# Half of the next query projection in the seam of a block, its weights split by two other engines, and one unsplit key tile of 13

## What was changed

Layer 0: the list of whole key tiles shrinks from three to one, so 2 more tiles per head pair are split. Layer 1: of the next block's query projection, the two groups of query rows 0 (one per pair of heads, 12 products each) move from steps 21 and 22 to the seam, the first before the last three key transposes, the second between two score quarters, into bank U; ScalarE copies that bank to SBUF. The next block's query weights are split by ScalarE and VectorE in 8 pieces during the K/V tiles 3 to 10, no longer by GpSimd, and the order of the weight loads follows.

```diff
         ADD_STEPS = {3: 0, 6: 1}
-        Q1_STEPS = {21: (0, 0), 22: (0, 1), 24: (1, 0), 25: (1, 1)}
-        SQUARE_STEPS = {23: 0, 26: 1}
+        Q1_STEPS = {24: (1, 0), 25: (1, 1)}
+        Q1_FIRST = [(0, 0), (0, 1)]
+        SQUARE_STEPS = {22: 0, 26: 1}
         KV_EARLY = 2
+        WQ_PARTS, WQ_AT = 2 * KT, 3
+
+        def wq_raw(n):
+            i, k = divmod(n, KT)
+            return raw_w[:, 1 - i, k * 2 * HD:(k + 1) * 2 * HD]
+
+        def wq_part(hl, n):
+            return wq_hl[hl][:, n // KT, n % KT, :]
         KV_BANKS = (2, 3, 0, 1, 6, 7, 2, 3, 6, 7, 2, 3, 6)
         AHEAD0 = 4
         RING0 = 6
-        WHOLE = (2, 6, 10)
+        WHOLE = (6,)
         MISC = 7
...
                 for dst, src in ((base_sb, base_t), (ag_sb, ag_t), (lorab_sb, lora_b),
                                  (baseb_sb[0:1], base_b)):
                     sp.dma_start(dst, src).then_inc(dma_ffn, 16)
-                with sp.Fori(0, KVH) as g:
-                    n = b * (KVH * SPLITB) + g * SPLITB + SPLIT0
+                n = b * (KVH * SPLITB) + SPLIT0
+                load(n, 1, raw_w[:, 1, :], wq[1, 0])
+                load(n + 1, 0, raw_w[:, 0, :], wq[1, 1])
+
+                def load_block(g, n):
                     load(n, 1, raw_w[:, 1, :], wo[g, 0])
                     load(n + 1, 0, kv_part(0), wk[g + 1])
                     load(n + 2, 1, kv_part(1), wv[g + 1])
-                    load(n + 3, 0, raw_w[:, 0, :], wq[g + 1, 0])
-                    load(n + 4, 1, raw_w[:, 1, :], wq[g + 1, 1])
-                    load(n + 5, 0, raw_w[:, 0, :], wo[g, 1])
+                    load(n + 3, 0, raw_w[:, 0, :], wo[g, 1])
+
+                with sp.Fori(0, KVH - 1) as g:
+                    m = b * (KVH * SPLITB) + g * SPLITB + (SPLIT0 + 2)
+                    load_block(g, m)
+                    load(m + 4, 1, raw_w[:, 1, :], wq[g + 2, 0])
+                    load(m + 5, 0, raw_w[:, 0, :], wq[g + 2, 1])
+                load_block(KVH - 1, n + ((KVH - 1) * SPLITB + 2))
                 if more:
                     sp.wait_ge(pe_pT, (b + 1) * (UNITS * STEPS) + PP0)
...
                         pool.wait_ge(pool_rk, blk * TT + (t + 1))
                     ld = blk * (3 * 16)
+
+                    pool.wait_ge(dve_wq, blk * WQ_PARTS + WQ_PARTS)
+                    pool.sem_inc(pool_split, 2)
                     m = t0 + (1 + TT)
                     def split_o(pair, slot, loads, m):
                             ins.then_inc(pool_wo, 1)
                         return ins
-                    split_o(0, 1, ld + 48, m)
+                    split_o(0, 1, ld + 64, m)
                     pool.wait_ge(pool_wo, blk * GRP + 2)
                     pool.sem_inc(pool_split, 1)
                     pool.wait_ge(pe_kv, blk * TT + (TT + KV0))
-                    split_chunk(0, ld + 64, pick(wkv_hl, every, 0), kv_raw(0), m + 3).then_inc(pool_split, 1)
-                    split_chunk(1, ld + 64, pick(wkv_hl, every, 1), kv_raw(1), m + 4).then_inc(pool_split, 1)
-                    split_chunk(0, ld + 80, pick(wq_hl, every, 0), q_raw(0), m + 5).then_inc(pool_split, 1)
-                    split_chunk(1, ld + 80, pick(wq_hl, every, 1), q_raw(1), m + 6).then_inc(pool_split, 1)
-                    split_o(1, 0, ld + 96, m + 6)
+                    split_chunk(0, ld + 80, pick(wkv_hl, every, 0), kv_raw(0), m + 3).then_inc(pool_split, 1)
+                    split_chunk(1, ld + 80, pick(wkv_hl, every, 1), kv_raw(1), m + 4).then_inc(pool_split, 1)
+                    split_o(1, 0, ld + 96, m + 4)
                     pool.wait_ge(pool_wo, blk * GRP + 4)
                     pool.sem_inc(pool_split, 1)
...
                     if k == 0:
                         pe.wait_ge(dve_u, u + U0_)
+                    if between and j == 0 and k == 0:
+
+                        pe.wait_ge(act_qraw, b * (KVH - 1) + (blk_in_b + 1))
                     dst = ps[:, U, (j % 2) * S:(j % 2 + 1) * S]
                     for i in range(min(2, TT - 2 * k)):
                         t = 2 * k + i
                 for q, h in plan.first_scores():
                     scores(0, q, h)
+                    if between and q == 0:
+                        between(-1)
                 for j, i in plan.others(-1, SCORE_AT):
                     scores(j, *QUARTERS[i])
                 for s in range(AHEAD):
...
                 for q in range(QT):
                     outputs(GRP - 1, q)
-            def queries1(q, pair, blk):
+            def queries1(q, pair, bank):
                 for k in range(KT):
-                    ins = unit_mm(pe, ps[:, q, pair * S:(pair + 1) * S],
+                    ins = unit_mm(pe, ps[:, bank, pair * S:(pair + 1) * S],
...
                         pe.wait_ge(dve_kT, blk * 4 + 2)
                         quarter(u0_, plan, 0, *FIRST_HALVES[0])
                 for t in range(TT - K_LAG, TT):
+                    if more and t == TT - 1:
+
+                        pe.wait_ge(dve_wq, blk * WQ_PARTS + WQ_PARTS)
+                        queries1(*Q1_FIRST[0], U)
                     k_transpose(t)
                 quarter(u0_, plan, 0, *FIRST_HALVES[1])
                 def next_block(s):
+                    if s < 0:
+                        queries1(*Q1_FIRST[1], U)
                     if s == min(Q1_STEPS):
-
-                        pe.wait_ge(pool_split, blk * SPLITB + (SPLIT0 + SPLITB - 1))
                         pe.wait_ge(dve_s, u0_ * 4 + (GRP * 4 + S0))
                     if s in Q1_STEPS:
-                        queries1(*Q1_STEPS[s], blk + 1)
+                        queries1(*Q1_STEPS[s], Q1_STEPS[s][0])
                     if s == BLOCK_STEPS:
                         for t in range(KV_EARLY):
                             kv_tile(t, blk + 1)
...
                 wait_alone(pe, (dve_xnT, b * 2 + 2))
                 pe.wait_ge(pool_split, b * (KVH * SPLITB) + SPLIT0)
-                for q, pair in Q1_STEPS.values():
-                    queries1(q, pair, b * KVH)
+                for q, pair in Q1_FIRST + list(Q1_STEPS.values()):
+                    queries1(q, pair, q)
                 for t in range(KV_EARLY):
                     kv_tile(t, b * KVH)
                 layer1_blocks(pe, lambda g, plan, more: attention1(b, g, plan, more))
...
                 for q in range(QT):
                     exps(0, q)
+                    if between and q == 0:
+                        between(-1)
                 for s in range(BLOCK_STEPS):
                     highs(*divmod(s, STEPS))
                     for j in plan.heads_done(s):
...
                     if n >= 2:
                         act.wait_ge(act_qss, blk * (QT * GRP) + (n - 1))
-                    act.activation(junk[:, n % 2, :], ps[:, q, j * P:(j + 1) * P], ACT.Square,
+                    act.activation(junk[:, n % 2, :], src[:, j * P:(j + 1) * P], ACT.Square,
                                    accum_out=qss[:, n:n + 1]).then_inc(act_qss, 1)
             def ctx_high(b, k):
                     copy(kT_hl[0][:, 512 * c:512 * c + n], ps[:, T[c % 2], 0:n],
                          scale=norm_w[:, 1:2]).then_inc(act_kT, 1)
+                def wq_high(n):
+                    act.wait_ge(dma_raw[1 - n // KT], blk * (3 * 16) + (48 + 16 * (n // KT)))
+                    act.wait_ge(pe_q, blk * QT + QT)
+                    copy(wq_part(0, n), wq_raw(n)).then_inc(act_wq, 1)
+
                 for t in range(TT):
                     kv(t)
+                    if 0 <= t - WQ_AT < WQ_PARTS:
+                        wq_high(t - WQ_AT)
                     if t == Q_AT:
                         for i in range(2):
                             act.wait_ge(pe_qT, blk * 2 + (i + 1))
                 def next_block(s):
+                    if s < 0:
+                        act.wait_ge(pe_q, blk * QT + (QT + 1))
+                        copy(nat[:, 0, :], ps[:, U, :]).then_inc(act_qraw, 1)
                     if s in SQUARE_STEPS:
-                        squares1(SQUARE_STEPS[s], blk + 1)
+                        q = SQUARE_STEPS[s]
+                        if q == 0:
+                            act.wait_ge(act_qraw, b * (KVH - 1) + (g + 1))
+                        squares1(q, blk + 1, nat[:, 0, :] if q == 0 else ps[:, q, :])
                 units(b * UNITS + g * GRP, plan, b, g, next_block if more else None)
...
                 for q in range(QT):
                     add_out(GRP - 1, q)
-            def q_norm(blk):
+            def q_norm(blk, raw_q):
                 dve.wait_ge(pool_rq, blk + 1)
                 for q in range(QT):
                     dve.tensor_tensor(nat[:, q, :].rearrange("p (h d) -> p h d", d=HD),
-                                      ps[:, q, :].rearrange("p (h d) -> p h d", d=HD),
+                                      raw_q[q].rearrange("p (h d) -> p h d", d=HD),
                                       strided(rq, q * GRP, (1, GRP), (0, HD)),
                                       ALU.mult).then_inc(dve_qn, 1)
```

(19 more changed lines are left out.)

## What the kernel has to compute

```python
# x: 4 x 256 x 512, context: 4 x 1601 x 512
x = x + L0_xattn(layernorm(x), ctx)   # 16 heads, rank-32 keys and values shared by the heads, softmax, values
x = x + L0_ffn(layernorm(x))          # dense + rank-16 experts, top 2 of 8
x = x + L1_xattn(layernorm(x), ctx, mask)
x = x + L1_ffn(layernorm(x))          # 16 gated experts, top 4, and a shared one

def L1_xattn(h, c, mask):             # 32 query heads, 8 key/value heads, 128 wide
    q = rmsnorm((h @ Wq.T) by heads, q_norm_w)
    k = rmsnorm((c @ Wk.T) by heads, k_norm_w); v = (c @ Wv.T) by heads
    p = softmax(q @ k.T / sqrt(128) + mask)
    return (p @ v) @ Wo.T             # 4 query heads share one k, v
```

## Where the time went without the edit

| | |
|---|---|
| time, median of 3 | 4259.15 us |
| profiled execution | 4263.39 us, span 4261.6 us, mean granted clock 0.97 |
| busy share of the span | PE 92%, PEld 80%, DVE 56%, ACT 45%, POOL 35% |
| chain that ended last, by engine | PE 81%, issue 7%, DVE 5%, POOL 3%, ACT 2%, DMA 1% |
| products of three (L715) | 2992.0 us busy, 18000 instructions |
| L715 waiting for a row maximum (L1439) | 77.2 us, 96 times, longest 1.5 us |
| transposes L883 waiting for exponentials (L1227) | 18.4 us, 32 times |
| L813 (layer 0) waiting for GpSimd's low part (L617) | 23.4 us, 44 times |

### One profiled run, no edit

The page is one execution under the profiler, slowest core; times in us unless marked ns, Lnnn a source line. Parts: engine busy times, 40 slices in busy tenths (PEclk is TensorE's granted clock), DMA queues, the critical chain, the costliest instruction groups (busy, mean ns, idle before and its releaser), DMA issues.

```text
span 4261.6 us, 78881 instructions
## 1 busy us (share of the span) xinstructions
PE 3914.4 (92%) x24716; PEld 3419.8 (80%) x24716; DVE 2374.9 (56%) x4692; ACT 1918.1 (45%) x4560; POOL 1473.0 (35%) x1822
## 2 busy tenths in 40 slices
PE   7889999989799999978899999898999999799999
PEld 4579888976588998956798889765898988688887
DVE  4456666556366666654556665663666666633333
ACT  4734454447444444447344454464454445211111
POOL 4623332225442233227233322254332333233221
PEclk8999999999999999989999999999999999799999
DMA  2000010010010001010000100100110011211110
GB/s 76 25 26 25 29 43 25 27 62 25 3 41 31 27 25 37 30 47 25 23 27 25 47 25 27 61 9 19 35 37 27 25 31 36 85 44 58 46 44 20
DMA packets 48836, 146.81 MB, mean 34 GB/s; under 512 B 7460, under 2 KB 7972, under 8 KB 48168
## 3 DMA queue, kind: packets, MB, share of 16 engines
q1 hardware_dynamic: 47592, 142.82, 10.1%
q10 hardware_dynamic: 1088, 2.10, 0.1%
HBM read 140.70 MB, written 4.19 MB: 34 GB/s over the span
## 4 chain that ended last, share of the span: by engine, by line
PE 81%; issue 7%; DVE 5%; POOL 3%; ACT 2%; DMA 1%; SPq 0%; DVEq 0%; POOLq 0%; ACTq 0%
PE ps L715 59%; PE ps L883 9%; POOL arena_r L617 2%; PE ps L781 2%; PE ps L801 2%; PE ps L818 2%; PE ps L813 1%; PE ps L814 1%; DVE arena_f L1439 1%; ACT arena_r L1168 1%; PE ps L759 1%; DMA arena_f<-in_ctx_t 1%; DVE arena_r L1408 1%; DVE arena_f L1457 1%; PE ps L980 1%
## 5 line engine op out<-in xcount | busy, mean ns | idle before, releaser
L715 PE MATMUL ps<-arena_r 128*128 128x256 f32 (+3 forms) x18000 | 2992.0, 319 | 153.3 <-DVE arena_f L1439 77.2
L715 PEld LDWEIGHTS ps<-arena_r 128*128 128x128 f32 (+1 forms) x18000 | 2580.4, 188 | 391.5 <-DVE arena_f L1439 96.7
L1408 DVE TENSOR_TENSOR arena_r<-ps,arena_r 128x512 fp32r<-128x512 f32 (+5 forms) x1472 | 754.7, 526 | 627.3 <-ACT arena_r L1168 620.8
L1168 ACT ACTIVATE arena_r<-ps 128x512 fp32r<-128x512 f32 (+7 forms) x1552 | 701.1, 472 | 804.8 <-PE ps L883 379.1
L1439 DVE CUSTOM_DVE_ANT_0 arena_f<-ps,arena_f 128x801 f32<-128x801 f32 (+1 forms) x512 | 523.2, 1022 | 269.4 <-PE ps L715 244.5
L583 POOL CAST arena_r<-arena_f 128x512 fp32r<-128x512 f32 (+1 forms) x261 | 188.1, 721 | 1034.9 <-PE ps L715 933.8
L883 PE MATMUL ps<-arena_f 128*128 128x128 f32 (+1 forms) x3328 | 507.1, 274 | 40.0 <-DVE arena_r L1408 21.5
L1227 ACT ACTIVATE arena_f<-arena_f 128x1601 f32<-128x1601 f32 x256 | 417.9, 1633 | 174.2 <-DVE arena_f L1443 174.1
L617 POOL TENSOR_TENSOR arena_r<-arena_f,arena_r 128x512 fp32r<-128x512 f32 x320 | 390.4, 1220 | 279.1 <-ACT arena_r L1168 206.9
L883 PEld LDWEIGHTS ps<-arena_f 128*128 128x128 f32 (+1 forms) x3328 | 377.0, 140 | 62.8 <-DVE arena_r L1408 31.6
L586 POOL TENSOR_TENSOR arena_r<-arena_f,arena_r 128x512 fp32r<-128x512 f32 (+1 forms) x261 | 346.3, 1327 | 20.9
(11 more groups left out here) (114 smaller groups left out, 2851.3 us busy)
## 6 DMA issues: line engine op xcount, KB each, us to landing
arena_f<-in_wq SPq DMA_DIRECT2D x66, 512.0 KB, 3.5
arena_f<-in_wo SPq DMA_DIRECT2D x64, 512.0 KB, 3.5
arena_f<-in_ctx_t SPq DMA_DIRECT2D x16, 800.5 KB, 8.6
arena_f<-in_wg SPq DMA_DIRECT2D x17, 512.0 KB, 3.6
arena_f<-in_wu SPq DMA_DIRECT2D x17, 512.0 KB, 4.5
arena_f<-in_wd SPq DMA_DIRECT2D x17, 512.0 KB, 5.3
arena_f<-in_wk SPq DMA_DIRECT2D x33, 256.0 KB, 2.6
arena_f<-in_wv SPq DMA_DIRECT2D x33, 256.0 KB, 2.6
```

The lines of the kernel that those rows point to most:

```text
L715: ins = pe.matmul(dst, left[a], right[c], start=start and n == 0, stop=stop and n == len(parts) - 1)
L1168: return act.activation(dst, src, ACT.Copy, **kw)
L1408: return dve.tensor_tensor(dst, src, raw(hi), ALU.subtract)
```

## Timing with the edit

Run time stayed within half a per cent, up by 0.24%.

The changed kernel takes 4267.67 us (median of 17 runs, 4263.94 to 4271.52), the kernel before 4256.66 us (17 runs, 4253.07 to 4260.62): ratio 1.0024, interval 1.0017 to 1.0031. It is 11 us slower, where 64 us faster was forecast.

What follows compares the result with a forecast made beforehand. The prediction took TensorE to set layer 1's pace, except at the seam, where it waits for VectorE's row maxima. Layer 1's 59 us and layer 0's 5 us off 4259 gave 4195 us, range 4165 to 4232.

Steps and rivals of the forecast that it cites:

- The layer 1 term: Seam between K/V projection and attention: query products moved before two TensorE waits gain 2.1 us a block, 28 blocks, 59 us.
- The premise: Layer 1, late in a block's attention: TensorE sets the pace, busy 25.00 us of 25.
- The layer 0 term: Layer 0: split tiles save TensorE at most 24 us; after ScalarE's 64 more copies and a slower last pair, 5 us gained.
- The strongest case for slower: Seam is VectorE's chain throughout, moved products postpone transposes and maxima (14 us); ScalarE limits layer 0 (10 more): 4283 us; chance 0.03.

## Looking back

### Why the prediction was wrong

**The layer 1 term was right.** The change moves half of the next query projection out of a stage where TensorE is saturated to the seam, where TensorE waits for row maxima. The prediction priced this at 28 blocks x 2.1 = 59 us. With that part alone the kernel took 4192.27 us against 4258.8: 66.5 us gained. The waits for row maxima fell from 77.2 to 15.8 us. Splitting the weights on ScalarE and VectorE during the K/V tiles cost nothing that shows: in a stretch with such tiles and most of a seam TensorE is now busy 25.00 us of 25. One reading was loose: the stretch with 25.00 us before (325 to 350 us), taken as late in the attention, lay for the most part in K/V tiles. The premise held all the same: from 400 to 425 us, which holds the steps with the query products, TensorE was busy 25.00 of 25, and from 375 to 400 us, earlier in the attention, 24.32.

**The layer 0 term was mis-sized, sign and all.** The prediction counted 5 us gained from two key tiles per head pair that are split into a high and a low part instead of left whole. With that part alone the kernel took 4332.57 us: 73.8 us lost. This is the main cause of the measured outcome, and GpSimd is why: it computes one low part per split tile, 12 instead of 10 of the 13 tiles of a pair, and takes one only every 1.5 to 1.6 us. TensorE's waits for these low parts rose from 23.4 us in 44 cases to 79.4 in 155, and layer 0 grew from 538.9 to 597.4 us.

**The step that failed** was the list of engines in the layer 0 term: it held nothing for GpSimd's 64 additional low parts. The prediction weighed TensorE's gain (two records of 611 ns against two of about 427) and ScalarE's load (22.15 of 25 us), and left out GpSimd, which stood in the same stretch with 18.86 of 25 us; of GpSimd it said only that it is relieved, which is true of the weights of layer 1. The 75% were not room for two more low parts, because GpSimd waits for its own last result before it starts the next, as the kernel's code asks. The kernel before, in the group of its page (busy us, mean ns) and in the view of waits (us in total, times, longest):

```profile
L617 POOL TENSOR_TENSOR arena_r<-arena_f,arena_r 128x512 fp32r<-128x512 f32 x320 | 390.4, 1220 | 279.1 <-ACT arena_r L1168 206.9
...
POOL arena_r L617 <- POOL arena_r L617: 72.2, 224, 0.6
```

That is 390.4 us of work in 320 low parts and 72.2 us of waiting for itself in 224 cases. Work and own wait together are (390.4 + 72.2) / 32 = 14.5 us per head pair, of the 538.9 / 32 = 16.8 us that a pair took, 86%. After, they are (468.0 + 102.5) / 32 = 17.8 of 18.7 us, 95%: GpSimd set the pace of the stage. The same two lines after:

```profile
L637 POOL TENSOR_TENSOR arena_r<-arena_f,arena_r 128x512 fp32r<-128x512 f32 (+1 forms) x384 | 468.0, 1219 | 262.6 <-ACT arena_r L1198 160.1
...
POOL arena_r L637 <- POOL arena_r L637: 102.5, 316, 0.6
```

The price could have been read from the kernel before. Where a low part waits for nothing else, it starts 0.34 us after the last one ended:

```profile
112.83 1.09 POOL L617 TENSOR_TENSOR arena_r<-arena_f,arena_r 128x512 fp32r<-128x512 f32 x1 [0.34 <-POOL arena_r L617]
```

At 1.22 + 0.34 = 1.56 us each, 12 low parts need 18.7 us where a pair took 16.8: for 32 pairs some 60 us more, an estimate made afterwards, against the 58.5 us by which layer 0 grew. That TensorE already waited for GpSimd could be read there too: 23.4 us of its idle time in front of the split product.

**ScalarE was not the limit**, though the prediction named it. With the two new low parts moved from GpSimd to VectorE early enough, and ScalarE's 12 copies and the 12 uses of the four high-part buffers kept, the kernel took 4205.83 us, 62 us less than the changed kernel; with two subtractions per pair that nobody else uses added to GpSimd in the kernel before, and nothing added to ScalarE, it took 4312.84 us, 54 us more. Moved to VectorE a step later in its order, the same low parts gained nothing (4268.5 us), because TensorE then waited 57.6 us for them.

**The strongest case for slower** was put at 4283 us, from key transposes that are postponed and from ScalarE in layer 0. The first did not happen (layer 1 became 61.3 us shorter), and the second named the wrong engine; the sign came out as in that case for another reason.

**What stays open.** With GpSimd back at 10 low parts and VectorE doing the other two, layer 0 took 541.0 us, against 535.0 with three whole tiles. So the 0.37 us per tile that the records promised TensorE was not seen. TensorE still waited 42.4 us for GpSimd in that run, in 80 cases, against 23.4 in 44 before; whether more relief would bring the gain was not tried. The 11 us lost on the passage from layer 0 to layer 1 came with the layer 0 part alone as well (239.6 us against 229.0), and with two more subtractions on GpSimd alone (243.0). Some 7 of them are TensorE's own: over the passages it was busy 168.3 us after and 161.3 before with the same number of products, at a granted clock of 0.77 to 0.80 against 0.82 to 0.85. Before the passage, from 75 to 175 us in layer 0, TensorE was busy 87.90 us after and 95.64 before, at a clock of 1.00 in both; no run separates what lowered the clock.

### What to carry to other kernels

Price every engine that a change loads by its period, start to start, not by its busy share: an engine that waits for its own results is full well below 100% busy. Here GpSimd at 75% busy was at 86% of the pace, and two more low parts on ten made it the limit. When two changes are bundled, forecast each from the stage where it acts and run each alone; here +73.8 and -66.5 us hid in a difference of 11. A piece of work moved to another engine has to stand in that engine's order where its inputs are ready and its reader is not yet waiting: one step earlier made 63 us (4268.5 against 4205.83).

### What the runs showed of the hardware

GpSimd's waits for itself turned out to let VectorE in. In the changed kernel the VectorE minimum of 4 columns, whose two inputs lie in SBUF, has a median of 0.40 us and takes 1.03 at the longest (0.76 and 1.17 in the kernel before); with GpSimd's wait for itself taken out of the changed kernel its median is 4.52:

```profile
L1508 DVE TENSOR_TENSOR arena_f<-arena_f x32: 161/400/1025, 57.5 to 2912.0; 128x4 f32<-128x4 f32 x32
...
L1506 DVE TENSOR_TENSOR arena_f<-arena_f x32: 161/4517/4574, 56.3 to 2926.5; 128x4 f32<-128x4 f32 x32
```

The columns after the count are the shortest, median and longest duration in ns. Without the wait VectorE did not get a turn between GpSimd's instructions, and ended when GpSimd's run ended: in one case GpSimd's run of seven subtractions ended at 126.54 us and the minimum, begun at 122.00, at 126.56. The kernel without the wait took 4284.68 us, 17 us more than the changed one. The low part on VectorE shows the milder form. It took 0.68 us at 115.81, where no GpSimd subtraction ran beside it, and 1.04 us at 108.54, where one ran until 109.04; with GpSimd's waits in place, in the first of the two runs that had it on VectorE, in batch 0:

```profile
L1469 DVE TENSOR_TENSOR arena_r<-arena_f,arena_r x16: 680/1034/1794, 66.3 to 211.8; 128x512 fp32r<-128x512 f32 x16
```

The Trainium skill's page "SBUF — State Buffer", section "Who interferes with whom", says that a VectorE instruction with two SBUF inputs contends with a GpSimd instruction that reads SBUF; its section "Summary: rules for kernel authors" says that the second to issue blocks until the first has finished. The traces agree on the blocking (161 ns against 4517 ns for the same instruction), but here the block lasted past the one instruction, through what was left of a run of seven. The reason that the page gives, a shared port, no run here can show.
